# Two transformer layers on one core: a new order of the work on all engines, late norms on ScalarE, values in two parts, nine filler products

## The edit

The lists of all engines for layers 2 and 3 get a new order. The normalizations of these two layers move from VectorE (x - mean) * rstd to ScalarE as x * rstd + shift, for which VectorE computes the negated mean and GpSimd one more product (`shift_back`); the residual sum is a function of its own, `row_sums`, so that it can stand apart from the statistics. The values of half a layer are announced and copied out in two parts of two banks (`v_ready` and `v_flat` once per bank). The masked key copies of `part_out` with k = 0 move from ScalarE to one operation of VectorE. Nine single products of `keep_busy` (five 256 wide, four 384 wide) stand at new places, and one `keep_busy` of three products becomes one of one. The lists of TensorE, ScalarE, GpSimd and VectorE follow, almost whole.

```diff
@@ -546,9 +546,9 @@
                     pool.wait_ge(veps_ready, PAIRS * layer + pair + 1)
                     pool.tensor_tensor(rstd[:, ts], veps[:, ts], neg_half[:, ts], ALU.pow).then_inc(rstd_ready, 1)
                     pool.wait_ge(rstd_ready, PAIRS * layer + pair + 1)
-                    if layer == 0:
+                    if layer != 1:
                         pool.tensor_tensor(shift_back[:, ts], neg_mean[:, ts], rstd[:, ts], ALU.mult).then_inc(shift_back_ready, 1)
-                        pool.wait_ge(shift_back_ready, pair + 1)
+                        pool.wait_ge(shift_back_ready, PAIRS * max(0, layer - 1) + pair + 1)
 
             rsqrt(0)
             pool.wait_ge(proj_ready, TT)
@@ -642,9 +642,8 @@
             rsqrt(1, range(3, 4))
             place_values(0, 0, 0, 16)
             low_parts(1)
-            place_values(0, 1, 0, 12)
+            place_values(0, 1, 0, 16)
             add_sets(0)
-            place_values(0, 1, 12, 16)
             add_sets(1)
             add_sets(2)
             add_sets(3)
@@ -656,9 +655,8 @@
             add_sets(7)
             rsqrt(2, range(2, 4))
             place_values(1, 0, 0, 16)
-            rsqrt(3, range(1))
             place_values(1, 1, 0, 16)
-            rsqrt(3, range(1, 4))
+            rsqrt(3)
 
         PREP = 12
 
@@ -919,12 +917,13 @@
                 block_out(j + 1)
             keep_busy(2, 10, 384)
 
-            def values(call, n, terms):
-
-                for g in range(4 * n, 4 * n + 4):
+            def values(g0, g1, terms):
+
+                for g in range(g0, g1):
                     for k, (x, w) in enumerate(terms):
                         mm = pe.matmul(values_out(g), padded(x, g), w, start=(k == 0 and g % 2 == 0), stop=(k == len(terms) - 1), skip_group_check=True)
-                mm.then_inc(v_ready, 1)
+                    if g % 2:
+                        mm.then_inc(v_ready, 1)
 
             def job(n, k):
...
@@ -1038,11 +1037,11 @@
             keep_busy(3, 4, 384)
             to_channels(2, 2)
             to_channels(2, 3)
-            keep_busy(3, 3, 384)
+            keep_busy(3, 1, 384)
             pe.wait_ge(wlate_in, 32)
             pe.wait_ge(heads_out, 1)
             pe.wait_ge(ends_act, 1)
-            values(0, 0, first_v)
+            values(0, 4, first_v)
             pe.wait_ge(vbd_zero, 16)
             pe.wait_ge(wqk_split, 2)
...
@@ -1076,24 +1075,27 @@
             job(1, 3)
             pe.wait_ge(s1_shifted, 2)
             scores(3)
-            turn(0)
             pe.wait_ge(jobs_dve, 2)
             job(1, 4)
-            times_v(0)
             pe.wait_ge(jobs_act, 8)
             job(1, 5)
+            keep_busy(OUT_BANK, 1, 384)
+            turn(0)
             pe.wait_ge(jobs_act, 10)
             pe.wait_ge(s1_shifted, 3)
             scores(4)
+            times_v(0)
             turn(1)
+            keep_busy(6, 1, 256)
             project(0, wo1a, wo1b)
             times_v(1)
+            keep_busy(6, 1, 256)
             turn(2)
             project(1, wo1a, wo1b)
             times_v(2)
+            turn(3)
             pe.wait_ge(s1_shifted, 5)
             scores(5)
-            turn(3)
             project(2, wo1a, wo1b)
             times_v(3)
             to_channels(3, 0)
@@ -1102,97 +1104,108 @@
             pe.wait_ge(s1_shifted, 6)
             scores(6)
             turn(4)
+            keep_busy(6, 1, 384)
             times_v(4)
-            to_channels(3, 2)
+            keep_busy(6, 1, 256)
             pe.wait_ge(s1_shifted, 7)
             scores(7)
+            to_channels(3, 2)
             to_channels(3, 3)
             project(4, wo1a, wo1b)
             pe.wait_ge(heads_out, 3)
             pe.wait_ge(ends_dve, 1)
             adapters(0)
             adapters(1)
+            turn(5)
             adapters(2)
-            turn(5)
             adapters(3).then_inc(logits_ready, 1)
             times_v(5)
+            keep_busy(6, 1, 256)
             turn(6)
             pe.wait_ge(hc_done, 1)
             part_opens(0, 0)
             project(5, wo1a, wo1b)
             times_v(6)
+            turn(7)
             part_opens(0, 1)
-            turn(7)
             turn_gates(0)
             times_v(7)
+            project(6, wo1a, wo1b)
             turn_adapted(0)
-            project(6, wo1a, wo1b)
+            project(7, wo1a, wo1b)
             part_ends(0, 0)
-            project(7, wo1a, wo1b)
             part_ends(0, 1)
             part_opens(0, 2)
             part_ends(0, 2)
-            pe.wait_ge(parts_out, 2)
-            values(1, 0, second_v)
-            pe.wait_ge(parts_out, 3)
+            pe.wait_ge(parts_dve, 1)
+            values(0, 2, second_v)
+            pe.wait_ge(parts_act, 1)
+            values(2, 4, second_v)
+            pe.wait_ge(parts_act, 2)
             pe.wait_ge(s1_shifted, 8)
             scores(8)
             pe.wait_ge(v_flat, 6)
             to_channels(3, 4)
             to_channels(3, 5)
+            to_channels(3, 6)
             pe.wait_ge(s1_shifted, 9)
             scores(9)
-            to_channels(3, 6)
             to_channels(3, 7)
+            keep_busy(6, 1, 384)
             pe.wait_ge(heads_out, 4)
             pe.wait_ge(ends_dve, 2)
             adapters(4)
+            adapters(5)
             pe.wait_ge(s1_shifted, 10)
             scores(10)
-            adapters(5)
+            adapters(6)
             turn(8)
-            adapters(6)
             adapters(7).then_inc(logits_ready, 1)
-            turn(9)
             pe.wait_ge(s1_shifted, 11)
             scores(11)
             times_v(8)
             pe.wait_ge(hc_done, 2)
             part_opens(1, 0)
+            project(8, wp2a, wp2b)
             part_opens(1, 1)
+            pe.wait_ge(o1_done, 9)
+            keep_busy(OUT_BANK, 1, 384)
+            turn_gates(1)
+            keep_busy(OUT_BANK, 1, 384)
+            turn_adapted(1)
+            turn(9)
+            part_ends(1, 0)
             times_v(9)
-            turn_gates(1)
-            project(8, wp2a, wp2b)
-            turn_adapted(1)
-            project(9, wp2a, wp2b)
-            part_ends(1, 0)
-            turn(10)
             part_ends(1, 1)
+            pe.wait_ge(parts_dve, 2)
+            values(4, 6, second_v)
             part_opens(1, 2)
             part_ends(1, 2)
-            pe.wait_ge(parts_out, 5)
-            values(1, 1, second_v)
-            pe.wait_ge(parts_out, 6)
+            pe.wait_ge(parts_act, 3)
+            values(6, 8, second_v)
+            pe.wait_ge(parts_act, 4)
             pe.wait_ge(s1_shifted, 12)
             scores(12)
+            turn(10)
+            pe.wait_ge(v_flat, 8)
+            scores(13)
+            project(9, wp2a, wp2b)
+            pe.wait_ge(s1_shifted, 13)
+            scores(14)
             turn(11)
             times_v(10)
-            pe.wait_ge(v_flat, 8)
-            scores(13)
-            pe.wait_ge(s1_shifted, 13)
-            scores(14)
-            project(10, wp2a, wp2b)
             turn(12)
-            times_v(11)
             pe.wait_ge(s1_shifted, 14)
             scores(15)
-            project(11, wp2a, wp2b)
+            times_v(11)
+            project(10, wp2a, wp2b)
             turn(13)
             times_v(12)
+            project(11, wp2a, wp2b)
             turn(14)
             times_v(13)
+            project(12, wp2a, wp2b)
             turn(15)
-            project(12, wp2a, wp2b)
             times_v(14)
             project(13, wp2a, wp2b)
             times_v(15)
@@ -1344,15 +1357,19 @@
                 copy(tokens(xt_hi[0:CB], n), images(xpb[0:CB], n)).then_inc(x_cast, 1)
                 copy(tokens(xt_hi[CB:128], n), images(xpb[0:CB], n)).then_inc(x_cast, 1)
 
-            def values_flat(call, n):
-
-                at = 2 * call + n
+            def values_flat(call, k):
+
+                at = 4 * call + k
                 act.wait_ge(v_ready, at + 1)
                 if call:
-                    act.wait_ge(v_placed, 16 * n + 16)
-                for k in range(2):
-                    g = 4 * n + 2 * k
-                    copy(v_f[:, g:g + 2, :], ps[:, 2 + k, :].rearrange("p (g c) -> p g c", g=2)[:, :, 0:C]).then_inc(v_flat, 1)
+                    act.wait_ge(v_placed, 16 * (k // 2) + 16)
+                copy(v_f[:, 2 * k:2 * k + 2, :], ps[:, 2 + k % 2, :].rearrange("p (g c) -> p g c", g=2)[:, :, 0:C]).then_inc(v_flat, 1)
+
+            def normalized_late(layer, p):
+
+                act.wait_ge(shift_back_ready, PAIRS * (layer - 1) + p + 1)
+                for t in (2 * p, 2 * p + 1):
+                    act.activation(x_tok[0:GT, t, :], h_tok[0:GT, t, :], ACT.Identity, bias=shift_back[0:GT, t:t + 1], scale=rstd[0:GT, t:t + 1]).then_inc(x_ready, 1)
 
             def keys_done(heads, stack, n, src, s):
 
@@ -1374,14 +1391,12 @@
 
                 act.wait_ge(parts_ready, 3 * n + k + 1)
                 src = ps[:, FF_BANKS[k], 0:HALF]
-                if k == 0:
```

(132 more changed lines are left out.)

## The computation

```python
def layernorm(x, eps=1e-5):
    m = mean(x, -1); v = var(x, -1)
    return (x - m) / sqrt(v + eps)

# layer 2: attention with two softmaxes, 12 heads of 16
q, k, v = x @ Wq, x @ Wk, x @ Wv          # q and k: 2 sets of 12 heads
out = softmax(q0 k0^T / 4) v - exp(lambda) * softmax(q1 k1^T / 4) v
h = layernorm(h + out @ Wo + bo)

# layer 3: attention whose q, k and v have 8 adapters of rank 16, 2 of them chosen for each token
probs = softmax(x @ Wg.T + bg); combine = the two largest, at their places
hw = (x @ A + ba) * combine
qkv = x @ Wqkv.T + bqkv + 2 * (hw @ Bm + combine @ bb)
out = softmax(q k^T / 4) v
h = layernorm(h + out @ Wproj.T + bproj)
```

## The kernel as it stood

| what | before |
|---|---|
| median of 3 runs | 297.07 us |
| the profiled execution, its own time | 297.36 us |
| its span in the trace | 295.1 us |
| mean granted clock of TensorE over the span | 0.959 |
| busy over the span: TensorE, VectorE, ScalarE, GpSimd | 264.5, 158.7, 126.1, 129.1 us |
| TensorE busy from 170 us to the end (125 us) | 107.1 us |
| first part of layer 3 (`part_out`, ScalarE): the masked key copies of k = 0, at 233.96 us | 2.05 us |
| last projection to the last norm's end | 287.7 to 291.8 us |

### Profiler output for the unedited kernel

One profiled execution on the slowest core, in us unless ns is written; L12 is line 12 of the kernel. 1 busy time (PEld: TensorE's weight loads), 2 busy tenths in 40 slices (PEclk: granted clock), 3 DMA queues, 4 the chain that ended last, 5 costly groups with the idle time before them and its releaser, 6 DMA issues.

```text
span 295.1 us, 6770 instructions
## 1 busy us (share of the span) xinstructions
PE 264.5 (90%) x2627; PEld 223.4 (76%) x2627; DVE 158.7 (54%) x478; ACT 126.1 (43%) x354; POOL 129.1 (44%) x189
## 2 busy tenths in 40 slices
PE   8979989968999999999999699979689996997990
PEld 8957679536999999999997379867587674866780
DVE  4876977883332211332200793499687616680873
ACT  5768774422244432334440038865223441345440
POOL 8670212216545667764423147777352017000711
PEclk9999999979999999999999999999966997899997
DMA  7999950253499999995001400000000000000001
GB/s 243 379 432 419 233 243 2 62 195 76 146 333 348 326 334 331 321 313 208 29 27 50 146 0 0 2 2 4 2 2 2 1 0 2 2 16 7 2 23 42
DMA packets 10011, 39.16 MB, mean 133 GB/s; under 512 B 1491, under 2 KB 5331, under 8 KB 7188
## 3 DMA queue, kind: packets, MB, share of 16 engines
q1 hardware_dynamic: 8059, 34.80, 33.2%
q0 software_dynamic: 1920, 3.93, 4.8%
HBM read 35.54 MB, written 3.19 MB: 131 GB/s over the span
## 4 chain that ended last, share of the span: by engine, by line
PE 69%; DVE 16%; ACT 7%; issue 4%; DMA 3%; POOL 1%; DVEq 0%; SPq 0%; POOLq 0%
PE ps L901 13%; PE ps L879 10%; PE ps L889 5%; PE ps L926 5%; PE ps L980 5%; PE ps L955 3%; ACT k_bd L1360 3%; PE ps L967 2%; PE ps L788 2%; PE ps L1017 2%; PE ps L672 2%; DVE s L1832 2%; DVE stats L1650 1%; PE ps L997 1%; DVE st L1825 1%
## 5 line engine op out<-in xcount | busy, mean ns | idle before, releaser
L547 POOL TENSOR_TENSOR rstd<-veps,neg_half 128x2 f32<-128x2 f32 x16 | 11.2, 700 | 62.8 <-DVE veps L1657 62.7
L1326 ACT ACTIVATE hid<-ps,w1t 128x128 f32<-128x128 f32 x72 | 19.9, 375 | 35.2 <-PE ps L890 24.5
L626 POOL COPY v_bd<-v_f 32x192 f32<-32x192 f32 x64 | 22.6, 353 | 21.7 <-issue 15.6
L577 POOL DMA_INDIRECT y_rows<-ys,to_row x20 | 19.8, 988 | 25.6 <-DVE ys L1799 23.2
L571 POOL DMA_INDIRECT xs<-x_rows,from_row x20 | 19.6, 980 | 22.3 <-PE ps L867 11.1
L1786 DVE COPY xga<-ps 128x128 f32<-128x128 f32 x20 | 5.8, 292 | 40.2 <-PE ps L867 40.0
L672 PE MATMUL ps<-w1a,consts 128*128 128x384 f32 x70 | 25.4, 512 | 1.6 <-DVE h_tok L1639 1.6
L901 PE MATMUL ps<-w1t,hid 128*128 128x192 f32 x144 | 24.6, 327 | 0.0
L901 PEld LDWEIGHTS ps<-w1t,hid 128*128 128x128 f32 x144 | 23.3, 190 | 0.0
L672 PEld LDWEIGHTS ps<-w1a,consts 128*128 128x128 f32 x70 | 13.5, 200 | 10.3 <-DVE h_tok L1639 2.2
L1825 DVE TENSOR_REDUCE st<-ps 128x24 f32<-128x600 f32 (+1 forms) x16 | 10.0, 622 | 20.8 <-PE ps L955 20.6
(11 more groups left out here) (296 smaller groups left out, 689.5 us busy)
## 6 DMA issues: line engine op xcount, KB each, us to landing
w1t<-in_wt SPq DMA_DIRECT2D x12, 1256.0 KB, 9.7
w1t_mid<-in_wt SPq DMA_DIRECT2D x3, 1256.0 KB, 11.8
w1t_top<-in_wt SPq DMA_DIRECT2D x3, 1256.0 KB, 10.4
pat<-in_pat SPq DMA_DIRECT2D x6, 496.0 KB, 6.2
w1t_low<-in_wt SPq DMA_DIRECT2D x2, 1256.0 KB, 7.7
w1a<-in_w1a SPq DMA_DIRECT2D x1, 1322.0 KB
y<-y_rows SPq DMA_DIRECT2D x8, 150.0 KB
w1b<-in_w1b SPq DMA_DIRECT2D x1, 835.2 KB
```

Of the source, the lines that this page charges most:

```text
L577: pool.indirect_dma_start(io["y_rows"], bass.IndirectOffsetOnAxis(to_row[:, j:j + 1], 0), ys[:, b, :], None).then_inc(scattered[b], 16)
L626: pool.tensor_copy(dst, src).then_inc(v_placed, 1)
L1326: ins = act.activation(hid[:, j % 2, 128 * k:128 * k + 128], hidden_out(j, k), ACT.Relu, bias=weights(j)[:, B1_AT + k:B1_AT + k + 1])
```

## A guess before measuring

The prediction took TensorE to bound the last two layers. It summed 3 us from part stages, 1.5 us from waits and 3 us from the clock, less 1 us filler and about 0.5 us tail, to 6 us: 291 us, range 285.5 to 298.

## Timing with the edit

| what | before | changed |
|---|---|---|
| median, first comparison | 297.74 us (4 runs) | 286.63 us (4 runs, 285.43 to 287.24) |
| median, second comparison, both on one chip | 299.01 us (7 runs) | 285.37 us (4 runs, 285.0 to 287.14) |
| the profiled execution, its own time | 297.36 us | 287.04 us |
| its span | 295.1 us | 285.2 us |
| mean granted clock over the span | 0.959 | 0.979 |

A ratio leaves out an execution that is over 1.5% above the fastest of its kernel.

A forecast was written before the change was run, and what follows sets the result against it.

The forecast's parts named there:

- two stretches at half clock follow waits: Last two layers: TensorE at 1.2 GHz about 216 to 226 and 247 to 253 us, losing about 5 and 3 us.
- One of the two stretches goes, or both shrink: Layers 2 and 3: filler and shorter waits keep one half-clock stretch away or shorten both, worth about 3 us.
- Shorter waits before the scores: TensorE's waits before the scores get shorter, 1 to 2 us, entered in the sum as 1.5 us.
- the way to 301 us: ScalarE's norms and job copies precede exponentials, softmax comes later, clock falls longer: 301 us; slower by over 1% had chance 0.15.
- The norms leave VectorE: Sixteen late normalizations of layers 2 and 3 leave VectorE, 0.41 us each, 6.5 us of its work in all.
- The masked key copies leave ScalarE's path: Two masked key copies, about 2 us each, leave ScalarE's path to the second and fourth value products; part stages gain 1.5 us each.
- The forecast's 3 us: The two part stages together, about 1.5 us each, from moved key copies and values in two parts.
- The filler is 4.6 us in all: Nine products of at most about 0.5 us on TensorE, mostly in waits; perhaps 1 us is not.
- The tail costs 0.5 us more: At the end, a negated mean and one more GpSimd operation join the last chain, costing less than about 0.5 us.

## Afterwards

### Why the prediction was right

The forecast was 291 us, 6 us less, within 285.5 to 298. Measured were 286.63 us, 11.1 us less, and in another comparison 285.37 us, 13.6 us less and just below the range. So the direction held, and the range, which was wide, held for the first of the two; the gain was about twice the forecast. The main cause is the order on ScalarE, with a swap on VectorE: in the kernel before, copies that were ready and that TensorE waited for stood behind an exponential that wasn't. Three neighbours swapped in the kernel before, with no filler and nothing moved between engines, brought 9.0 of the 13.6 us at the medians (289.98 against 299.01 us, ratio 0.9674, 0.9629 to 0.9718), and 5.5 of 11.3 us from layer 2's first transpose to the last product in the executions that have a trace. In these, two waits of TensorE, of 1.9 and 2.5 us, became none and 0.8 us, a wait of 1.6 us came up elsewhere, and the time lost at 1.2 GHz fell from 8.5 to 3.4 us of full-speed work.

Point by point:

- **The kernel is bound by TensorE, and two stretches at half clock follow waits.** Right. In the changed kernel both are gone.
- **One of the two stretches goes, or both shrink, worth 3 us.** This is the term that was most mis-sized: both went, 8.5 us of full-speed work. Not all of it turns into time. With filler alone in the waits of the old order the loss at half clock fell to 1.7 us, and the kernel gained 4.7 us (ratio 0.9824, 0.9779 to 0.9869).
- **Shorter waits before the scores, 1.5 us.** Too small. All waits of TensorE that the trace lists behind layer 2's first transposes went from 10.8 to 3.1 us, and to 7.7 us with the nine filler products left out. In both cases 1.7 us of the difference are the waits for masked keys. The forecast put the waits down to scores and transposed tokens that hang on VectorE and ScalarE. For the wait of 2.5 us it was a queue: ScalarE had been idle for 2.28 us ahead of the exponential that stood before the copy, and the copy's input lay ready for 1.9 us. The forecast named the new order of ScalarE as the way to 301 us, since it would put work ahead of the exponentials; a copy put ahead of one turned out to be the largest part of the gain.
- **The norms leave VectorE.** Right in direction, and the forecast gave them no term of their own. With the norms back on VectorE the changed kernel takes 287.48 us, 2.1 us more; by the stages 1.9 us of gain lie in layer 2's second half, and 0.3 us are lost at the end.
- **The masked key copies leave ScalarE's path, 1.5 us for each half.** Right: with them back on ScalarE the kernel takes 287.78 us, 2.4 us more, of it 1.0 us by the values of the first half and 1.1 us in the stage of the second. The forecast's 3 us stood for the values in two parts as well, which wasn't tried alone.
- **The filler is 4.6 us in all, and 1 us of it lies outside the waits.** The forecast took the row's 0.51 us for a product. It is one instruction of two; by their starts a product 384 wide holds TensorE for 0.65 us and one 256 wide for 0.44 to 0.54 us, about 5 us for the nine. In traced executions at full clock the difference with and without it is 0.2 us (107.18 and 106.95 us). Without it three of four executions had a lower mean clock and took 3.9 to 5.6 us longer than the fourth; at the medians the filler is worth 4.0 us, by the ratios 2.4 us with intervals that overlap.
- **The tail costs 0.5 us more.** From the start of the last product to the end of the span it was 7.4 us before (287.69 to 295.1) and is 7.1 us now (278.09 to 285.2). The chain that the forecast names did get longer: from the start of the last sum to the end it is 6.6 us, where it was 6.3, with one more product on GpSimd (0.19 us) and a norm of a pair that takes 0.98 us on ScalarE against 0.67 us on VectorE. But the last sum begins 0.53 us behind the start of the last product (278.62 us), where it began 1.15 us behind it (288.84 us), since VectorE still normalized the pair ahead.

The parts overlap. Swaps 9.0, filler 4.0, key copies 2.4, norms 2.1 and filler in the old order 4.7 us don't add up to 13.6: idle time that one of them takes away isn't there for the others, and each also acts through the clock. How the remainder splits among the other moves in the lists stays open.

Of the clock, the Trainium skill, "TensorE: Matmul & The Clock Gate", section "What's actually happening", says that the slow state is the default and activity releases it. The traces agree for the two stretches at 0.5 (216 to 226 and 247 to 253 us before): TensorE was busy for 4.8 of the 8 us ahead of the first, with 0.51 of 2 us at its lowest, and for 0.31 of 2 us where the second begins. But not every such wait lowers the clock. The kernel before in a stretch of 2 us ahead of all these:

```profile
194.00:196.00 2.00, 0.68 (x5) 0.68 (x6) 2.00 (x2) 0.10 (x1) 1.80 (x4) 1.00 0.00 0
```

It stayed at 1.00 in this stretch and in those that follow, up to 216 us.

### What to carry to other kernels

Before weighing what an engine is loaded with, look at what stands ahead of a late copy in its list: if that engine was idle just before the instruction ahead of it, waiting for a third engine, and the copy's own input was long there, swap the two. Then look again, as the next pair of the same form may come up behind it. On TensorE such a wait can cost twice, once as the wait and once as half clock behind it, as it did at both places here. Filler products in waits that can't be removed were cheap (0.2 us for nine here) and the times with them were steadier; they didn't replace the order.

### What was not expected of the hardware

The same kernel without filler, on the same chip, kept the clock at 1.00 from 168 to 276 us in its traced execution (mean 0.987, 285.4 us; its longest wait there was 1.1 us) and had a mean of 0.961 to 0.971 in three others (289.3 to 291.0 us). The same program can thus keep or lose the clock, and one profile doesn't tell. The Trainium skill, "TensorE: Matmul & The Clock Gate", section "What's actually happening", calls the warm-up variable from run to run for one kernel; the runs here show a mean clock that varies, and since the slower executions have no trace, not where it fell.

A norm on ScalarE, with scale and bias read for each partition, takes 0.54 us for 192 columns against 0.41 us on VectorE. By the Trainium skill, "ScalarE: Activation LUTs", section "What ACT_TABLE_LOAD costs", an activation with two such operands would take an estimated 186 + 2 x 93 + 0.833 x 192 = 532 ns; the trace's mean of 539 ns agrees.
